# Layer 0 of a four-layer AdaLN network: channel mixing of x ahead of the product with W0, W0 as the stationary operand, two halves, an fp32 merge and another order of loads

## The edit

- Loads: `first` (with what was `second`) goes ahead of the merge's factors; then the mixing constants (`mix_a`), then a new copy of x in row layout (`xr`, 1 MB, into the place of `rows`), then W0 in two loads of 512 KB, then x as before (`x0`, `x1`), then the rest.
- Merge: 8 products of 512 columns in plain fp32 on the unsplit factors, in place of 24 in fp32r on split ones. VectorE only scales one factor.
- Layer 0: the bias is spread over four banks, and x is mixed onto it (16 fp32 products of 128 columns). ScalarE and VectorE split the mixed x from PSUM into its parts. Then W0 is multiplied in two halves of 256 columns with W0 stationary (96 fp32r products of 256 columns). The sums of W0's columns, `add_mixed_bias` of layer 0 and the copy of `rows` are gone.
- The small network's products have short fp32 products (`keep_warm(2)`) between them where parts of the merge were.

```diff
@@ -86,17 +86,17 @@
     ("condT", B), ("W0_0", P), ("W0_2", P), ("b0_0", 1), ("b0_2", 1), ("W1_0", P), ("W1_2", P), ("b1_0", 1),
     ("b1_2", 1), ("W2_0", MK), ("W2_2", MK), ("b2", 2 * MK), ("in_tile", T), ("place", P), ("cw1", P), ("cw3", P),
     ("fside", 1))
-FIRST_PARTS = {"first": slice(0, FIRST["W1_0"].start), "second": slice(FIRST["W1_0"].start, FIRST["cw1"].start),
-               "third": slice(FIRST["cw1"].start, FIRST_W)}
-MIXP, MIXP_W = columns(("mask", NB), ("bk0", MK), ("bk2", MK), ("wk0", C * MK), ("wk2", C * MK), ("ident", P),
+FIRST_PARTS = {"first": slice(0, FIRST["cw1"].start), "third": slice(FIRST["cw1"].start, FIRST_W)}
+MIXP, MIXP_W = columns(("mask", NB), ("bk0", MK), ("bk2", MK), ("wk0", C * MK), ("ident", P), ("wk2", C * MK),
                        ("adapter", 1), ("lower", E1 * E1))
+MIXP_PARTS = {"mix_a": slice(0, MIXP["wk2"].start), "mix_b": slice(MIXP["wk2"].start, MIXP_W)}
 MERGE, MERGE_W = columns(("coef", ER), ("scal", ER), ("Bf0", D), ("A0", D), ("Bf1", D), ("A1", D))
 MERGE_PARTS = {"merge0": slice(0, MERGE["A0"].stop), "merge1": slice(MERGE["Bf1"].start, MERGE_W)}
 LATER, LATER_W = columns(("bias0", S), ("bias2", S), ("outb", S), ("interb", FK), ("A1", S * NF1), ("A2", S * R2))
...
-WARM = 11
+WARM = 10
...
 
-            def load_w0(q):
-                sp.dma_start(raw[:, W0, q], a["pieces"][W0][:, q * D:(q + 1) * D]).then_inc(w0_loaded[q], 16)
-
+            def load_mix(name):
+                part = MIXP_PARTS[name]
+                sp.dma_start(mixp[:, part], a["mixp"][:, part]).then_inc(loaded[name], 16)
+
+            def load_w0(n):
+                sp.dma_start(raw[:, W0, 2 * n:2 * n + 2].rearrange("p s f -> p (s f)"),
+                             a["pieces"][W0][:, 2 * n * D:2 * (n + 1) * D]).then_inc(w0_loaded[n], 16)
+
+            load_first("first")
             load_merge("merge0")
-            load_first("first")
-            load_first("second")
             load_merge("merge1")
-            load_x(0)
-            load_w0(0)
-            load_x(1)
-            for q in range(1, S):
-                load_w0(q)
-            load("mixp", mixp[:])
+            load_mix("mix_a")
+            load("xr", rows_all[:, 0:T * D])
+            for n in range(2):
+                load_w0(n)
+            for h in range(HALVES):
+                load_x(h)
+            load("bands", bands[:])
             load_first("third")
             load("later", later[:])
-            load("bands", bands[:])
+            load_mix("mix_b")
...
             sp.wait_ge(w0_lo, S)
-            sp.wait_ge(w_summed, 1)
             load_piece(up_piece(0))
...
             nc_sum = nc.gpsimd.tensor_tensor
-            pool.wait_ge(w0_added, 2)
-            link(nc_sum(w_sum[:], raw[:, W0, 0], raw[:, W0, 1], ALU.add))
-            pool.wait_ge(w0_added, 3)
-            link(nc_sum(w_sum[:], w_sum[:], raw[:, W0, 2], ALU.add))
-            pool.wait_ge(w0_added, 4)
-            nc_sum(w_sum[:], w_sum[:], raw[:, W0, 3], ALU.add).then_inc(w_summed, 1)
...
             pool.wait_ge(mix_ready, 1)
+            pool.wait_ge(w0_lo, S)
             small_low(BANDS, *small_bands)
+            pool.wait_ge(loaded["mix_b"], 16)
             mixing_products(nc.gpsimd, 1, 2).then_inc(prod2_ready, 1)
             piece_low(W2)
             small_low(A2S, *small_a2)
...
-            def merge_term(e, n):
-                u, v = TERMS[n]
-                pe.wait_ge(a_lo if u == "lo" else a_hi, e + 1)
-                pe.wait_ge(bf_lo if v == "lo" else bf_hi, e + 1)
+            def merge_rank(e):
+                pe.wait_ge(bf_scaled, e + 1)
                 for q in range(S):
-                    last = product(psum[:, 4 + q, :], low_rank[u]["A"][:, e, q * P:(q + 1) * P],
-                                   low_rank[v]["Bf"][:, e, :], e == 0 and n == 0, e == ER - 1 and n == 2)
-                    if e == ER - 1 and n == 2:
+                    last = product(psum[:, 4 + q, :], rank_in[e][:, tile(q)], rank_out[e], e == 0, e == ER - 1)
+                    if e == ER - 1:
                         last.then_inc(merged, 1)
 
...
             pe.wait_ge(filled, 1)
             keep_warm(WARM)
-            for n in range(3):
-                merge_term(0, n)
             pe.wait_ge(loaded["first"], 16)
             hidden_layer(0, lambda s: condT)
-            merge_term(1, 0)
-            pe.wait_ge(loaded["second"], 16)
+            keep_warm(2)
             pe.wait_ge(h_gelu, 1)
             hidden_layer(1, lambda s: h0[:, s, :])
-            merge_term(1, 1)
+            keep_warm(2)
             do_attention()
-            merge_term(1, 2)
-
-
-            def do_z0(k, tiles):
-
-                for terms in ((0, 2), (1,)):
-                    for t in tiles:
-                        x = turned_in(act2, t // HT)
-                        for n in terms:
-                            i, j = TERMS[n]
-                            pe.wait_ge(w0_lo if i == "lo" else w0_hi, k + 1)
-                            pe.wait_ge(x_lo if j == "lo" else x_hi, 2 * (t // HT) + k // 2 + 1)
-                            last = product(psum[:, t, :], x[j][:, k, t % HT * P:(t % HT + 1) * P],
-                                           piece[i][W0][:, k], k == 0 and n == 0, k == S - 1 and n == 1)
-                        if k == S - 1 and n == 1:
-                            last.then_inc(z0_done, 1)
-
-            def do_mix0(h):
-                pe.wait_ge(z0_kept, HT * (h + 1))
-                if h:
-                    pe.wait_ge(bias_added, HALVES)
+            pe.wait_ge(loaded["merge0"], 16)
+            merge_rank(0)
+            pe.wait_ge(att_ready, 1)
+            product(psum[:, 3, 0:T * 2 * MK], first[0:B, FIRST["place"]],
+                    att_tiles[:].rearrange("p t n k -> p (t n k)")).then_inc(att_placed, 1)
+            pe.wait_ge(loaded["merge1"], 16)
+            merge_rank(1)
+
+            def do_mix0(s):
+                for t in range(T):
+                    last = product(psum[:, s, tile(t)], rows[:, t, tile(s)], mix[0][:, t, :], False, t == T - 1)
+                last.then_inc(mixed0, 1)
+
+            def do_z0(h, k, n):
+
+                i, j = TERMS[n]
+                pe.wait_ge(w0_lo if i == "lo" else w0_hi, k + 1)
+                pe.wait_ge(x_lo if j == "lo" else x_hi, k + 1)
                 for s in range(S):
-                    for t in range(HT):
-                        last = product(bank_pair(h)[:, s, t * P:(t + 1) * P],
-                                       rows[:, HT * h + t, s * P:(s + 1) * P], mix[0][:, HT * h + t, :])
-                    if s % 2:
-                        last.then_inc(mixed0, 1)
+                    if k == 0 and n == 0 and s % 2 == 0:
+                        pe.wait_ge(w0_added, 2 * h + s // 2 + 1)
+                    last = product(bank_pair(h)[:, s, :], piece[i][W0][:, k, tile(s)],
+                                   act2[j][:, k * ROWS + h * HR:k * ROWS + (h + 1) * HR],
+                                   k == 0 and n == 0 and s % 2 == 0, k == S - 1 and n == 2 and s % 2 == 1)
+                    if k == S - 1 and n == 2 and s % 2:
+                        last.then_inc(z0_done, 1)
...
-            do_z0(0, range(HT))
-            pe.wait_ge(att_shifted, 1)
-            do_z0(0, range(HT, T))
-            do_z0(1, range(T))
-
-
-            pe.wait_ge(att_ready, 1)
-            pe.wait_ge(w0_added, 2)
-            product(psum[:, 4, 0:T * 2 * MK], first[0:B, FIRST["place"]],
-                    att_tiles[:].rearrange("p t n k -> p (t n k)")).then_inc(att_placed, 1)
-            do_z0(2, range(T))
+            pe.wait_ge(att_kept, 1)
+            for s in range(S):
+                spread_bias(0, s, False)
+            pe.wait_ge(mix_ready, 1)
+            pe.wait_ge(loaded["xr"], 16)
+            for s in range(S):
+                do_mix0(s)
+
+            for k in range(S):
+                for n in range(3):
+                    do_z0(0, k, n)
+            pe.wait_ge(x_lo, S)
             pe.wait_ge(loaded["third"], 16)
             for s in range(2):
-                last = product(psum[:, 5, s * B:(s + 1) * B], first[:, FIRST[("cw1", "cw3")[s]]], condT)
+                last = product(psum[:, 0, s * B:(s + 1) * B], first[:, FIRST[("cw1", "cw3")[s]]], condT)
             last.then_inc(ctx_done, 1)
-            pe.wait_ge(w0_added, S)
-            spread_bias(0, 6)
-            do_sums(0, 7)
-            do_z0(3, range(T))
-            pe.wait_ge(mix_ready, 1)
-            pe.wait_ge(ctx_kept, 1)
-            do_mix0(0)
-            pe.wait_ge(sums_kept, 1)
-            do_mix0(1)
+            for k in range(S):
+                for n in range(3):
+                    do_z0(1, k, n)
...
+            pe.wait_ge(ctx_kept, 1)
             do_turn(1, x1_done)
             do_conv(0, 0, (2,))
...
-            def x_high(k, h):
-                act.wait_ge(loaded[f"x{h}"], 16)
```

(184 more changed lines are left out.)

46 lines of the change are left out of this document (17 added, 29 removed).

## The computation

```python
def _L0_cond_ref(x, embedding, W0, b0, W1, b1, W2, b2, weight, bias_k):
    h = jax.nn.gelu(embedding @ W0 + b0, approximate=False)
    h = jax.nn.gelu(h @ W1 + b1, approximate=False)
    att = jax.nn.softmax(h @ W2 + b2, axis=-1)             # (batch, 8)
    agg_w = jnp.einsum('bk,koi->boi', att, weight[..., 0])  # a 32x32 channel mix of each batch
    agg_b = att @ bias_k
    return jnp.einsum('boi,bih->boh', agg_w, x) + agg_b[:, :, None]

def _L0_ffn_ref(x, W, bias, A, Bf, coeffs, scales):
    out = jnp.einsum('bsd,od->bso', x, W) + bias
    xa = jnp.einsum('bsd,erd->ebsr', x, A)
    upd = jnp.einsum('ebsr,eor,e->bso', xa, Bf, coeffs * scales)
    return out + upd

x = x + _L0_ffn_ref(_L0_cond_ref(x, cond, ...), ...)   # layer 0; x is (128, 32, 512)
x = x + _L1_ffn_ref(_L1_cond_ref(x, cond, ...), ...)   # grouped convolution, gated low-rank adapters
x = x + _L2_ffn_ref(_L2_cond_ref(x, cond, ...), ...)   # as layer 0, with adapters chosen by batch
x = x + _L3_ffn_ref(_L3_cond_ref(x, cond, ...), ...)   # convolution, then 512 -> 2048 -> 512 with gelu
```

## The kernel as it stood

| what | value |
| --- | --- |
| time, median of 3 runs | 198.42 us (198.0 to 199.29) |
| the profiled execution: its own time, and the span of its slowest core (core 5) | 198.42 us, 196.6 us |
| spans of the 8 cores | 193.9 to 196.6 us |
| mean granted TensorE clock, median of each die | 0.961, 0.961 |
| TensorE busy with matmuls, share of the span | 180.5 us, 92% |
| VectorE, ScalarE, GpSimd busy | 80.3, 74.2, 62.5 us |
| TensorE's share of the chain that ended last | 74% |
| HBM traffic of the core | 14.59 MB read, 1.05 MB written |

### Its profile

How to read it: one execution, slowest core, us unless ns; L and a number is a source line. 1 busy time by engine, 2 the same in 40 slices (tenths; PEclk the granted TensorE clock), 3 DMA queues, 4 the chain that set the end, 5 groups by cost and what they waited for, 6 DMA issues and landing times.

```text
span 196.6 us, 2388 instructions; the slowest of 8 cores (193.9 to 196.6 us)
## 1 busy us (share of the span) xinstructions
PE 180.5 (92%) x914; PEld 150.5 (77%) x914; DVE 80.3 (41%) x160; ACT 74.2 (38%) x140; POOL 62.5 (32%) x59
## 2 busy tenths in 40 slices
PE   7695994989998997998999999999999999999991
PEld 7583672878886996997789888888888888888880
DVE  0623778648737767854752331111110111111142
ACT  3206424264513382147317911626245152222200
POOL 2000232719290000019904980543709072000000
PEclk9999699589999999699999999999999999999997
DMA  5999812300000000600550056014050000000025
GB/s 138 265 240 256 308 59 82 133 2 0 3 0 0 0 3 0 213 0 3 213 212 3 13 203 213 2 37 180 0 213 0 0 0 3 0 0 0 0 80 133
DMA packets 4251, 15.79 MB, mean 80 GB/s; under 512 B 528, under 2 KB 1296, under 8 KB 3088
## 3 DMA queue, kind: packets, MB, share of 16 engines
q1 hardware_dynamic: 4176, 15.64, 25.6%
q10 hardware_dynamic: 64, 0.00, 0.0%
HBM read 14.59 MB, written 1.05 MB: 80 GB/s over the span
## 4 chain that ended last, share of the span: by engine, by line
PE 74%; DVE 9%; ACT 8%; DMA 3%; issue 3%; DVEq 0%; ACTq 0%
PE psum L443 72%; DMA merge_pack<-in_merge 3%; ACT piece_hi L837 2%; DVE chunks_summed L1164 2%; DVE piece_raw L979 1%; PE psum L562 1%; PE psum L543 1%; DVE piece_lo L983 1%; ACT piece_hi L779 1%; ACT L788 1%; ACT hidden_hi L819 1%; ACT hidden_lo L819 1%; DVE att_by_batch L1009 1%; ACT rows L848 1%; ACT windows_hi L825 1%
## 5 line engine op out<-in xcount | busy, mean ns | idle before, releaser
L414 POOL TENSOR_TENSOR piece_lo<-piece_raw,piece_hi 128x512 fp32r<-128x512 f32 x36 | 46.8, 1332 | 66.2 <-ACT piece_hi L837 66.2
L1201 DVE TENSOR_TENSOR hidden_lo<-scratch,hidden_hi 128x512 fp32r<-128x512 f32 x16 | 12.7, 792 | 67.4 <-ACT hidden_hi L929 67.4
L924 ACT ACTIVATE scratch<-psum,later_pack 128x512 f32<-128x512 f32 x16 | 11.0, 689 | 46.4 <-PE psum L443 46.4
L443 PE MATMUL psum<-hidden_hi,piece_hi 128*128 128x512 f32 x64 | 25.4, 397 | 0.0
L443 PE MATMUL psum<-hidden_lo,piece_hi 128*128 128x512 f32 x64 | 25.3, 396 | 0.0
L443 PE MATMUL psum<-hidden_hi,piece_lo 128*128 128x512 f32 x64 | 25.3, 396 | 0.0
L443 PE MATMUL psum<-piece_hi,turned_hi 128*128 128x280 f32 (+1 forms) x48 | 17.7, 384 | 2.3 <-ACT piece_hi L779 2.3
L837 ACT CAST piece_hi<-piece_raw 128x512 fp32r<-128x512 f32 x36 | 19.4, 621 | 0.0
L443 PE MATMUL psum<-turned_hi,piece_hi 128*128 128x512 f32 (+1 forms) x72 | 18.0, 371 | 0.0
L443 PE MATMUL psum<-turned_hi,piece_lo 128*128 128x512 f32 (+1 forms) x72 | 17.6, 366 | 0.0
L443 PE MATMUL psum<-turned_lo,piece_hi 128*128 128x512 f32 (+1 forms) x72 | 17.5, 365 | 0.0
(11 more groups left out here) (152 smaller groups left out, 262.7 us busy)
## 6 DMA issues: line engine op xcount, KB each, us to landing
piece_raw<-in_pieces SPq DMA_DIRECT2D x9, 1024.0 KB, 5.9
residual<-in_xT SPq DMA_DIRECT2D x2, 512.0 KB, 9.8
piece_raw<-in_pieces SPq DMA_DIRECT2D x4, 256.0 KB, 12.3
out<-rows SPq DMA_DIRECT2D x3, 256.0 KB, 3.5
merge_pack<-in_merge SPq DMA_DIRECT2D x1, 514.0 KB, 6.1
merge_pack<-in_merge SPq DMA_DIRECT2D x1, 512.0 KB, 7.0
lora_pack<-in_lora SPq DMA_DIRECT2D x1, 512.0 KB, 15.7
bands<-in_bands SPq DMA_DIRECT2D x1, 384.0 KB, 14.8
```

The source lines that it names most:

```text
L414: last = nc.gpsimd.tensor_tensor(part["lo"], raw[:, n % RAW_SLOTS, q], part["hi"].bitcast(F32), ALU.subtract)
L443: return nc.tensor.matmul(dst, lhsT, rhs, start=start, stop=stop)
L924: nc.scalar.activation(hidden[:, f % 2], up_ps(f), ACT.Gelu_apprx_tanh, bias=later[:, LATER["interb"]][:, f:f + 1]).then_inc(gelu, 1)
L1201: nc.vector.tensor_tensor(hid["lo"][:, slot], hidden[:, f % 2], hid["hi"][:, slot].bitcast(F32), ALU.subtract).then_inc(hid_lo, 1)
```

## A guess before measuring

TensorE was taken to bound the kernel after layer 0; merge, bias, mixing and W0 terms start the turn 9 us earlier, so 198.4 less 9 is 189.4 us. The range, its limits not given, covers late loads, slow merge clock and slightly more gain.

## Measured

The kernel now needs 2.9% less time.

The changed kernel takes 192.27 us (192.21 to 192.42, 4 runs) against 198.25 us (198.0 to 199.29, 4 runs) of the kernel before: a ratio of 0.9708, with a 95% interval of 0.9662 to 0.9754. That is 6.0 us less.

The account below looks back on a forecast made before the run.

Parts of the forecast that it names:

- TensorE is the bound, and all behind the turn moves with it: After layer 0: TensorE bounds the kernel; all behind the residual's turn, 46.1 us before, keeps its order and work.
- The waste in the tail of the old layer 0: End of old layer 0: TensorE busy 3.6 of 6.8 us, then last W0 quarter at clock 0.61, 36.8 to 42.2 us.
- The terms of the sum: Layer 0: matrix, merge, bias spreading, mixing, W0 products and an allowance put the turn at about 37 us, 9 earlier.
- matrix ready near 18.5 us: Layer 0: small network done at about 9 us, then VectorE's chain gives the mixing matrix near 18.5 us.
- merge done by 17 us: Merge on TensorE: eight plain fp32 products of 512 columns take 7.6 us and end by 17 us.
- mixing ended at about 24 us: Layer 0: spreading the bias at 1.8 us and mixing at 3.8 us last up to about 24 us.
- 11.5 us for the W0 products plus 1.5 us of allowance: Layer 0 after mixing: 24 groups of four products at 0.48 us; allowance for VectorE's splits and the context product.
- The spreading of the bias: Layer 0, summed with mixing after the merge: spreading the bias costs 1.8 us.
- The plain fp32 products of 512 columns: Merge: 0.95 us each, four times the 0.24 us of 128 columns; the merge is dearer or equal.
- The load of x for the additions: Loads: x arrives twice, 1 MB more; at 260 GB/s the second copy lands near 24 us, ahead of its use.
- The turn starts when the W0 products end: End of layer 0: after the W0 products and 1.5 us of allowance, the turn starts at about 37 us.
- The clock as the way to slower: Merge, mixing and 96 products at 1.2 GHz: layer 0 ends near 54 us, kernel about 206 us; slower by over 1%: 0.04.

## Looking back

### Why the prediction was right on the side and the range, and 3 us too high on the gain

**Main cause.** The kernel is 6.0 us faster (192.27 against 198.25 us, ratio 0.9708, interval 0.9662 to 0.9754) because the mixing matrix of layer 0 is ready by the end of the merge, at 18.8 instead of 35.3 us on the slowest core, so that mixing can come first. TensorE then works nearly without a stop from 8.9 us to the end of the W0 products at 35.7 us, where the kernel before needed until 46.1 us. The two longest of its stops there were for the first high part of W0 and for ScalarE's diagonals of the bias:

```profile
19.87 0.50 PE L443 MATMUL psum<-piece_hi,turned_hi 128*128 128x512 f32 x1 [2.26 <-ACT piece_hi L779]
33.66 0.47 PE L443 MATMUL psum<-hidden_hi,ones 128*128 128x512 f32 x1 [2.58 <-ACT hidden_hi L819]
```

With the small network put back behind the first half of the merge and the product that places the attention behind the second, the matrix came at 25.7 us, the turn of the residual (the first work of TensorE behind layer 0) started at 45.98 us, as before, and the gain was gone: a ratio of 1.0027 to the kernel before, with an interval of 0.9997 to 1.0058. So the early matrix is needed for the gain. Whether mixing first is needed too isn't shown, as no run has the network early and the mixing last.

**TensorE is the bound, and all behind the turn moves with it: right in the main.** On the slowest core the turn started at 46.0 us before and 39.6 us after, 6.4 us earlier, and the time fell by 6.0 us. With the bias's products, sums and additions left out of the kernel before, it started at 43.0 us and the time was 194.5 us against 197.5 us beside it. But over the eight cores the medians show that some of it is given back: the turn came 7.6 us earlier (37.7 against 45.3 us) and the span was 5.6 us shorter (189.0 against 194.65 us). In the 8 us behind the start of the turn the granted clock was 0.61 to 0.80 on the changed kernel's cores and 1.00 on all cores before.

**The waste in the tail of the old layer 0: right, with its size in part open.** The prediction laid the stop at 30.0 to 36.8 us and the slow clock behind it to the separate bias and column sums. Leaving the products, sums and additions of the bias out of the kernel before gained 3.0 us (ratio 0.9846, interval 0.9802 to 0.989). TensorE then waited 2.8 us for the copy of the rows, and ScalarE's bias diagonals, left in by that run, were part of what held the copy up. So 3.0 us is what is shown for the bias, and not its upper bound.

**The terms of the sum: near on the slowest core.** Forecast and measured there: matrix ready near 18.5 us, 18.8; merge done by 17 us, 17.5; mixing ended at about 24 us, 23.7; 11.5 us for the W0 products plus 1.5 us of allowance, 12.2 in all. Two terms were off. The spreading of the bias was put at 1.8 us, a figure that the rows named for it don't show, and took 2.45 us (17.54 to 19.99 us) with the stop for the low diagonal. The plain fp32 products of 512 columns were put at 0.95 us each; their records are 0.43 us apart at full clock, 0.86 us for one, and on the seven cores where the clock was full all through the merge it took 7.1 us and the W0 products ended at 33.3 to 34.0 us. The fp32 merge was indeed not dearer on the path: with 24 fp32r products in its place the kernel took 193.1 us, with an interval of the ratio (0.9689 to 0.9802) that overlaps the change's. The load of x for the additions landed before its use: 15.6 us after its issues at 4.7 and 5.9 us, for an addition at 29.5 us at the earliest.

**The turn starts when the W0 products end: wrong, and this is the step that failed.** The sum took the turn to follow the last W0 products, with VectorE's work before it covered by a small allowance. It left out that the change moves the load of the ids to the end of the first loads and VectorE's operations on them in front of the addition to the residual, which the turn needs. They began when the ids landed, at 29.8 us, and lasted to 37.7 us, because GpSimd was at work: TensorE stood still from 35.7 to 39.6 us, and the first eight turns then took 1.97 instead of 1.04 us, at a granted clock of 0.50. The stop is there on all eight cores, 3.3 to 4.2 us long. With the load of the ids and VectorE's operations on them put back at the start, it was gone and the median span of the cores with a clock above 0.94 fell from 189.0 to 184.3 us. The fastest of five executions of that kernel took 187.0 us, though their median was 202.0 us. So the forecast of 9 us of gain lies between the measured 6.0 us and the 10.5 us of that one execution (against 197.5 us of the kernel before beside it).

That the turn did start near the forecast 37 us on seven cores, at 37.1 to 38.2 us, is luck: their W0 products ended about 2 us earlier than in the sum, and the stop that it left out came on top.

**The clock as the way to slower: it came only in part.** The prediction feared 1.2 GHz in merge, mixing and W0 products, and 206 us. Its sign of it is in the trace of the kernel before: four fp32r products of 512 columns took 1.91 us at 9.7 us and 1.07 us at 26.3 us, though the clock column shows 1.00 for both stretches. In the changed kernel the mean granted clock was 0.82 in the merge on the slowest core (0.50, the lower level, from 8.9 to 11 us) and 1.00 on the other seven, and 1.00 from 17.5 to 35.7 us on all. The slow clock that costs comes behind the stop at 35.7 us: 0.50 from 39.6 to 41.0 us, 0.76 to 46.0 us. The Trainium skill, "TensorE: Matmul & The Clock Gate", section "HAM oscillation — how this bites in real kernels", warns of idle gaps in TensorE's work. By that section the trace agrees: the granted clock is below full speed behind the gap on all eight cores, and it was 1.00 from 36 to 46 us on a core without the gap, with the ids chain moved away. It isn't the only thing that lowers the clock: two other cores of that same execution had 0.81 from 14 to 46 us, without such a gap, and why stays open.

### What to carry to other kernels

When TensorE needs a small operand (here a mixing matrix) for work that could come first, compute it ahead of the large work that runs beside it, and check the ready time of that operand before counting products. Read VectorE's program order in front of the operation that releases TensorE: small operations that are needed only layers later don't belong there, least of all behind the last load of a queue. When GpSimd is busy at that moment, price small VectorE operations with SBUF operands by GpSimd's operations, not by their size. Look at all cores before you judge a sum by the profile of the slowest: here seven of eight started the turn 1.5 to 2.5 us earlier than the one whose trace was read. And when you take a part out of a kernel to price it, take out what the other engines do for it as well.

### What the hardware showed that was not expected

A VectorE operation on 48x16 or 48x20 elements that takes 0.16 to 0.25 us alone took 0.51 to 2.35 us beside GpSimd, and ended each time within 0.1 us of GpSimd's operation: the cast from 29.83 to 32.16 us beside a GpSimd operation from 29.73 to 32.14 us. With GpSimd held, the same chain, with its ids as late, took 1.5 us instead of 7.9 us. The Trainium skill, "SBUF — State Buffer", section "Who interferes with whom", says that VectorE and GpSimd share a pair of SBUF ports as an exclusive lock for a whole instruction, for casts and `tensor_scalar` in the two-port modes and for operations with two SBUF inputs. By that section the trace agrees, and it does so too on the other side: the additions to the residual, with one input in PSUM and one in SBUF, took 1.65 us for four while GpSimd was at work (with the chain moved away, from 30.44 us), 0.41 us each.

In the trace of the kernel before the same effect is visible in the low parts of W0: `piece_lo` at 27.22 us took 1.28 us beside GpSimd's sum, and the one at 24.65 us 0.67 us without it.
